# Attention block on eight cores: row maxima of two heads in one instruction, cross value products as four 64x64 tiles, new instruction orders

### Which function is being tuned?

```python
x = x + attn(layernorm(x))             # self-attention, 16 heads of width 16
x = x + xattn(layernorm(x), context)   # cross-attention, 16 heads of width 64
x = x + ffn(layernorm(x))              # entmax-gated low-rank mixture

# attn
scores = einsum('bhqd,bhkd->bhqk', q, k) * scale
scores = scores.at[:, :, 0, -1].set(NEG); scores = scores.at[:, :, -1, 0].set(NEG)
weights = softmax(scores, axis=-1)
out = einsum('bhqk,bhkd->bhqd', weights, v) ...  @ Wo.T

# xattn
k, v = split(context @ w_kv)           # per head
out = softmax(q @ k.T * SCALE) @ v     # then out @ w_out + b_out, times tanh(gate)
```

### What does the change do?

Three things are changed. MX units hold a pair of heads instead of one head: two matmuls, on partitions 0 to 63 and 64 to 127, write the two banks of a duo (two neighbouring banks), and one maximum instruction reads both, so 64 units become 32. The B units use only the two 64x64 diagonal blocks of a pair's `vd` in place of the whole 128x128 block: two pairs make four matmuls, each placed in a quarter of the array, and a unit writes to two banks. So that the four quarters differ, the heads of every second pair are swapped, in the weights on the host and by the column placement `m ^ pp`. The order lists of all engines but the DMA queue's are new.

```diff
-WIDE = ("SL",)
+WIDE = ("SL", "B", "MX")
-MX_UNITS = tuple((j, p, t, m) for j, (pairs, tiles) in enumerate(MAX_GROUPS) for p in pairs for t in tiles for m in range(2))
+MX_UNITS = tuple((j, p, t) for j, (pairs, tiles) in enumerate(MAX_GROUPS) for p in pairs for t in tiles)
...
                 # value_out (B)
-                y = fill(pe, "B", 0, n)
+                fill(pe, "B", 0, n)
+                y = duo("B", 0, n)
                 for pp in range(2):
-                    last = mm(y[:, D * pp:D * pp + D], vd[:, 2 * n + pp, :], xwo[:, 2 * n + pp, :], True, True)
+                    for m in range(2):
+                        r0, c0 = XD * m, SK * (m ^ pp)
+                        last = mm(y[c0:c0 + SK, pp, 0:D], vd[r0:r0 + XD, 2 * n + pp, r0:r0 + SK], xwo[r0:r0 + XD, 2 * n + pp, :],
+                                  True, True, tile_position=(r0, c0))
...
                 # score_max (MX)
-                rows = slice(S_HEAD * m, S_HEAD * m + S_HEAD)
-                mm(fill(pe, "MX", 0, i), st[rows, p, Q_SIDE, tile_tokens(t)], st[rows, p, K_SIDE, :], True, True
-                   ).then_inc(full("MX", 0, i), 1)
+                fill(pe, "MX", 0, i)
+                y = duo("MX", 0, i)
+                for m in range(2):
+                    rows = slice(S_HEAD * m, S_HEAD * m + S_HEAD)
+                    last = mm(y[:, m, :], st[rows, p, Q_SIDE, tile_tokens(t)], st[rows, p, K_SIDE, :], True, True)
+                last.then_inc(full("MX", 0, i), 1)
...
                 # save_value_out (BC)
-                run(b_cat[:, 2 * n:2 * n + 2, :], y.rearrange("p (h f) -> p h f", h=2), ACT.Identity, scale=gate_t[:]
+                run(b_cat[:, 2 * n:2 * n + 2, :], duo("B", 0, n)[:, :, 0:D], ACT.Identity, scale=gate_t[:]
...
                 # reduce_max (MXR)
-                col = len(pairs) * m + p - pairs[0]
+                by_head = mx[:, j % 2, t, 0:2 * len(pairs)].rearrange("p (m n) -> p m n", m=2)[:, :, p - pairs[0]]
-                V.tensor_reduce(mx[:, j % 2, t, col:col + 1], y, axis=AX, op=ALU.max).then_inc(read("MX", 0, i), 1)
+                V.tensor_reduce(by_head, duo("MX", 0, i)[:], axis=AX, op=ALU.max).then_inc(read("MX", 0, i), 1)
...
                 # host
+    heads = np.arange(H).reshape(PAIRS, 2)
+    heads[1::2] = heads[1::2, ::-1]
+    heads = heads.reshape(-1)
+    w_value = w_kv[:, INNER:].reshape(D, H, XD)[:, heads].reshape(D, INNER)
+    w_xout = np.asarray(L0_xattn_w_out).reshape(H, XD, D)[heads].reshape(INNER, D)
```

ScalarE's order up to the eighth exponential, before and after (SE are copies of the stacks, KS, KC, VS2, VC, AW copies for the cross-attention):

```diff
-    ("X1E", 0, 0), ("X1E", 0, 1), ("QKH", 0, 0), ("QKH", 0, 1), ("SE", 0, 0), ("SE", 0, 1), ("QKH", 0, 2), ("KS", 0, 0),
-    ("KC", 0, 0), ("QKH", 0, 3), ("GT", 0, 0), ("NG", 0, 0), ("SE", 0, 2), ("VS2", 0, 0), ("SE", 0, 3), ("SE", 1, 2),
-    ("AW", 0, 0), ("E", 0, 0), ("E", 0, 1), ("NG", 0, 1), ("E", 0, 2), ("E", 0, 3), ("E", 0, 4), ("AW", 0, 1), ("VC", 0, 0),
-    ("E", 0, 5), ("E", 0, 6), ("E", 0, 7), ("SE", 1, 3), ("E", 0, 8), ("AW", 0, 2), ("E", 0, 9), ("NG", 0, 2), ("E", 0, 10),
...
+    ("X1E", 0, 0), ("X1E", 0, 1), ("GT", 0, 0), ("QKH", 0, 0), ("QKH", 0, 1), ("SE", 0, 0), ("SE", 0, 1), ("QKH", 0, 2),
+    ("QKH", 0, 3), ("SE", 0, 2), ("KS", 0, 0), ("NG", 0, 0), ("KC", 0, 0), ("VS2", 0, 0), ("E", 0, 0), ("SE", 0, 3),
+    ("SE", 1, 2), ("E", 0, 1), ("E", 0, 2), ("E", 0, 3), ("NG", 0, 1), ("E", 0, 4), ("AW", 0, 0), ("E", 0, 5), ("E", 0, 6),
+    ("VC", 0, 0), ("AW", 0, 1), ("E", 0, 7), ("E", 0, 8), ("E", 0, 9), ("E", 0, 10), ("BC", 0, 0), ("E", 0, 11),
```

More of the change, by code:

```diff
@@ L103 @@
     ("L1S", 0, 0), ("L1S", 0, 1), ("L1A", 0, 0), ("L1A", 0, 1), ("L1A", 0, 2), ("L1A", 0, 3), ("X1E", 0, 2), ("X1E", 0, 3),
-    ("QKL", 0, 0), ("QKL", 0, 1), ("SE", 1, 0), ("SE", 1, 1), ("VS", 0, 0), ("MXR", 0, 0), ("MXR", 0, 1), ("MXR", 0, 2),
-    ("QKL", 0, 2), ("MXR", 0, 3), ("MXR", 0, 4), ("MXR", 0, 5), ("MXR", 0, 6), ("MXR", 0, 7), ("MXR", 0, 8), ("MXR", 0, 9),
-    ("QKL", 0, 3), ("MXR", 0, 10), ("MXR", 0, 11), ("MXR", 0, 12), ("MXR", 0, 13), ("MXR", 0, 14), ("MXR", 0, 15),
-    ("MXR", 0, 16), ("MXR", 0, 17), ("MXR", 0, 18), ("MXR", 0, 19), ("MXR", 0, 20), ("MXR", 0, 21), ("MXR", 0, 22),
-    ("MXR", 0, 23), ("MXR", 0, 24), ("MXR", 0, 25), ("MXR", 0, 26), ("MXR", 0, 27), ("MXR", 0, 28), ("VS", 0, 1),
-    ("MXR", 0, 29), ("MXR", 0, 30), ("MXR", 0, 31), ("MXR", 0, 32), ("MXR", 0, 33), ("MXR", 0, 34), ("MXR", 0, 35),
-    ("MXR", 0, 36), ("MXR", 0, 37), ("MXR", 0, 38), ("MXR", 0, 39), ("MXR", 0, 40), ("MXR", 0, 41), ("MXR", 0, 42),
-    ("MXR", 0, 43), ("MXR", 0, 44), ("MXR", 0, 45), ("MXR", 0, 46), ("MXR", 0, 47), ("MXR", 0, 48), ("MXR", 0, 49),
-    ("MXR", 0, 50), ("MXR", 0, 51), ("MXR", 0, 52), ("MXR", 0, 53), ("MXR", 0, 54), ("MXR", 0, 55), ("MXR", 0, 56),
-    ("MXR", 0, 57), ("MXR", 0, 58), ("MXR", 0, 59), ("MXR", 0, 60), ("MXR", 0, 61), ("MXR", 0, 62), ("MXR", 0, 63),
[9 rows of a table removed]
+    ("QKL", 0, 0), ("QKL", 0, 1), ("SE", 1, 0), ("SE", 1, 1), ("QKL", 0, 2), ("MXR", 0, 0), ("MXR", 0, 1), ("MXR", 0, 2),
+    ("VS", 0, 0), ("MXR", 0, 3), ("MXR", 0, 4), ("QKL", 0, 3), ("MXR", 0, 5), ("MXR", 0, 6), ("MXR", 0, 7), ("MXR", 0, 8),
+    ("MXR", 0, 9), ("VS", 0, 1), ("MXR", 0, 10), ("MXR", 0, 11), ("MXR", 0, 12), ("MXR", 0, 13), ("MXR", 0, 14),
+    ("MXR", 0, 15), ("MXR", 0, 16), ("MXR", 0, 17), ("MXR", 0, 18), ("MXR", 0, 19), ("MXR", 0, 20), ("MXR", 0, 21),
+    ("MXR", 0, 22), ("MXR", 0, 23), ("MXR", 0, 24), ("MXR", 0, 25), ("MXR", 0, 26), ("MXR", 0, 27), ("MXR", 0, 28),
[9 rows of a table added]
 )
 POOL_ORDER = (
[5 rows of a table removed]
[5 rows of a table added]
     ("R3", 1, 0), ("R3", 1, 1), ("P2", 1, 0),
@@ L565, in value_out @@
                 pe.wait_ge(xwo_loaded, 16)
-                y = fill(pe, "B", 0, n)
+                fill(pe, "B", 0, n)
+                y = duo("B", 0, n)
                 for pp in range(2):
-                    last = mm(y[:, D * pp:D * pp + D], vd[:, 2 * n + pp, :], xwo[:, 2 * n + pp, :], True, True)
+                    for m in range(2):
+                        r0, c0 = XD * m, SK * (m ^ pp)
+                        last = mm(y[c0:c0 + SK, pp, 0:D], vd[r0:r0 + XD, 2 * n + pp, r0:r0 + SK], xwo[r0:r0 + XD, 2 * n + pp, :],
+                                  True, True, tile_position=(r0, c0))
                 last.then_inc(full("B", 0, n), 1)
             def score_max(_, i):
-                _, p, t, m = MX_UNITS[i]
-                if i % (4 * TT) == 0:
+                _, p, t = MX_UNITS[i]
+                if i % (2 * TT) == 0:
                     pe.wait_ge(stack_in[p // 2], 1)
-                rows = slice(S_HEAD * m, S_HEAD * m + S_HEAD)
-                mm(fill(pe, "MX", 0, i), st[rows, p, Q_SIDE, tile_tokens(t)], st[rows, p, K_SIDE, :], True, True
-                   ).then_inc(full("MX", 0, i), 1)
+                fill(pe, "MX", 0, i)
[4 more added lines that the diff above has]
+                last.then_inc(full("MX", 0, i), 1)
             def turn_max(_, j):
@@ L820, in save_value_out @@
                     act.wait_ge(gate_done, 1)
-                y = filled(act, "B", 0, n)
-                run(b_cat[:, 2 * n:2 * n + 2, :], y.rearrange("p (h f) -> p h f", h=2), ACT.Identity, scale=gate_t[:]
+                filled(act, "B", 0, n)
+                run(b_cat[:, 2 * n:2 * n + 2, :], duo("B", 0, n)[:, :, 0:D], ACT.Identity, scale=gate_t[:]
                     ).then_inc(read("B", 0, n), 1)
@@ L1003, in reduce_max @@
             def reduce_max(_, i):
-                j, p, t, m = MX_UNITS[i]
+                j, p, t = MX_UNITS[i]
                 pairs = MAX_GROUPS[j][0]
-                col = len(pairs) * m + p - pairs[0]
-                y = filled(dve, "MX", 0, i)
+                by_head = mx[:, j % 2, t, 0:2 * len(pairs)].rearrange("p (m n) -> p m n", m=2)[:, :, p - pairs[0]]
+                filled(dve, "MX", 0, i)
                 if i == 0:
@@ L1360 @@
     wk = tiled(w_kv[:, :INNER], KT)
+    heads = np.arange(H).reshape(PAIRS, 2)
[3 more added lines that the diff above has]
+    w_xout = np.asarray(L0_xattn_w_out).reshape(H, XD, D)[heads].reshape(INNER, D)
     shared = {"w_qkvo": w_qkvo, "cols": cols, "consts": consts, "select": select.reshape(P, 2 * SIDES * P),
-              "wv": tiled(w_kv[:, INNER:], KT), "wqt": tiled(np.asarray(L0_xattn_w_q).T, PAIRS),
-              "xwo": tiled(np.asarray(L0_xattn_w_out), PAIRS), "late": late}
+              "wv": tiled(w_value, KT), "wqt": tiled(np.asarray(L0_xattn_w_q).T, PAIRS),
+              "xwo": tiled(w_xout, PAIRS), "late": late}
     shared = {name: np.ascontiguousarray(a) for name, a in shared.items()}
```

### What does the profiler show before the change?

The page is one execution under the profiler, slowest core; times in us unless marked ns, Lnnn a source line. Parts: engine busy times, 40 slices in busy tenths (PEclk is TensorE's granted clock), DMA queues, the critical chain, the costliest instruction groups (busy, mean ns, idle before and its releaser), DMA issues.

```text
span 142.2 us, 2444 instructions; the slowest of 8 cores (140.8 to 142.2 us)
## 1 busy us (share of the span) xinstructions
PE 133.9 (94%) x836; PEld 91.9 (65%) x836; DVE 100.3 (71%) x268; ACT 82.2 (58%) x161; POOL 39.9 (28%) x60
## 2 busy tenths in 40 slices
PE   4969999999999999999999999999999999996992
PEld 4747756456653345345458677887888888975970
DVE  0382699899989997595003579999998889985022
ACT  3013612859787899999998455538354304923700
POOL 8250000005507000004600447863548213010000
PEclk9999999999999999999999999999999999999999
DMA  3999999800000000000000000000000000000103
GB/s 91 222 325 299 341 339 347 308 6 0 1 7 2 0 2 2 5 0 1 1 5 0 0 0 0 2 5 2 0 0 0 2 0 5 0 0 0 42 0 111
DMA packets 2780, 8.79 MB, mean 62 GB/s; under 512 B 572, under 2 KB 1348, under 8 KB 2128
## 3 DMA queue, kind: packets, MB, share of 16 engines
q1 hardware_dynamic: 2480, 8.55, 18.5%
q10 hardware_dynamic: 288, 0.08, 0.3%
HBM read 8.07 MB, written 0.52 MB: 60 GB/s over the span
## 4 chain that ended last, share of the span: by engine, by line
PE 70%; DVE 14%; issue 6%; DMA 3%; POOL 2%; ACT 1%; POOLq 1%; DVEq 0%; ACTq 0%
PE duo L462 64%; PE duo L473 7%; DMA res<-in_x 3%; DVE xn L946 2%; DVE stat L936 1%; DVE stat L952 1%; POOL rstd L1209 1%; DVE en L929 1%; DVE kd L1058 1%; DVE kd L1028 1%; ACT v_all L777 1%; POOL rstd L1216 1%; DVE mv L938 1%; POOLq L193 1%; POOL en_v L1297 1%
## 5 line engine op out<-in xcount | busy, mean ns | idle before, releaser
L1013 DVE TENSOR_REDUCE mx<-duo 128x1 f32<-128x512 f32 x64 | 39.7, 682 | 3.5 <-PE duo L462 3.2
L777 ACT ACTIVATE probs<-duo 128x512 f32<-128x512 f32 (+1 forms) x52 | 27.3, 597 | 3.9 <-PE duo L462 2.2
L462 PE MATMUL duo<-st 64*128 64x512 f32 (+1 forms) x144 | 22.9, 407 | 0.0
L462 PEld LDWEIGHTS duo<-st 64*128 64x128 f32 x144 | 11.5, 184 | 14.1 <-issue 13.2
L462 PE MATMUL duo<-probs,v_all 128*32 128x512 f32 (+1 forms) x120 | 16.0, 514 | 0.0
L777 ACT ACTIVATE wv<-duo 128x512 f32<-128x512 f32 x20 | 11.5, 612 | 1.5 <-PE duo L462 1.0
L462 PE MATMUL duo<-a_cat,x1t_hi 128*128 128x512 f32 x32 | 10.8, 419 | 0.0
L1293 POOL TENSOR_TENSOR probs<-probs,cst 128x512 f32<-128x512 f32 x8 | 8.4, 1056 | 3.7 <-DVE cst L1053 3.7
L1209 POOL TENSOR_TENSOR rstd<-var,powers 128x1 f32<-128x1 f32 x8 | 4.5, 563 | 16.5 <-DVE var L942 16.4
L777 ACT ACTIVATE o_t<-duo 128x256 f32<-128x256 f32 (+1 forms) x9 | 4.3, 485 | 7.6 <-PE duo L473 6.0
L462 PE MATMUL duo<-o_t 128*128 128x256 f32 x32 | 8.0, 389 | 0.0
(11 more groups left out here) (157 smaller groups left out, 273.1 us busy)
## 6 DMA issues: line engine op xcount, KB each, us to landing
late<-in_late SPq DMA_DIRECT2D x1, 1680.0 KB, 21.3
ctxwk<-in_ctx_wk SPq DMA_DIRECT2D x1, 1088.0 KB, 9.9
wqt<-in_wqt SPq DMA_DIRECT2D x1, 1024.0 KB, 12.0
wv<-in_wv SPq DMA_DIRECT2D x1, 1024.0 KB, 14.5
xwo<-in_xwo SPq DMA_DIRECT2D x1, 1024.0 KB, 18.2
res<-in_x SPq DMA_DIRECT2D x2, 256.0 KB, 5.1
o_t<-in_w_qkvo SPq DMA_DIRECT2D x2, 256.0 KB, 6.2
w_vo<-in_w_qkvo SPq DMA_DIRECT2D x1, 512.0 KB, 11.2
```

The source lines that it names most:

```text
L462: return nc.tensor.matmul(dst, lhs, rhs, start=start, stop=stop, **kw)
L777: return nc.scalar.activation(dst, src, f, **kw)
L1013: V.tensor_reduce(mx[:, j % 2, t, col:col + 1], y, axis=AX, op=ALU.max).then_inc(read("MX", 0, i), 1)
```

### How long did it take before?

| | us |
|---|---|
| median of 3 runs | 144.13 |
| the profiled execution | 143.95 |
| its span on the slowest core | 142.2 |
| TensorE busy | 133.9 |
| VectorE busy | 100.3 |
| ScalarE busy | 82.2 |
| GpSimd busy | 39.9 |

### What happened to the run time?

The kernel now needs 1.5% more time.

The kernel became slightly slower: 145.31 and 146.74 us against 143.62 and 144.13 us before, a ratio of 1.0146 (95% interval 1.0096 to 1.0196). By their median, over the eight cores of one profiled execution each, the span went from 141.45 to 142.55 us.

A forecast was written before the change was run, and what follows sets the result against it. It took VectorE to bound the kernel up to about 50 us and ScalarE from 49 us on. Its gains were judged to end the last exponential 3.5 us earlier: 144.1 - 3.5 = about 140.6 us, range 137.6 to 143.4.

The forecast's parts named there:

- The 3.5 us of the forecast: Self-attention: the last exponential should end about 3.5 us earlier, taking the kernel from 144.1 to about 140.6 us.
- VectorE as the limit up to 50 us: Up to about 50 us VectorE is nearly always busy with row maxima, 6.56 and 6.37 of 7 us in two slices.
- 2.3 us of VectorE saved by the merged maximum: Row maxima: one instruction over two banks takes an estimated 1.14 us instead of 1.21; 32 save about 2.3 us.
- run dry from 49 us on: From 49 us on ScalarE is full with the exponentials, 6.90 and 7.00 of 7 us, and VectorE lacks work.
- TensorE "mostly waits for banks": Up to the exponentials' end TensorE shows as busy throughout, with modelled ends, but was said mostly to wait for banks.
- the 2 us of the value products: Value products: four side-by-side tiles should halve 4.3 us of TensorE, 2 us less, mostly off the path.
- ScalarE's idle time would be filled: Exponentials start ahead of two stack copies, so ScalarE's idle 2.87 and 1.39 us in two slices is filled earlier.
- The transfer of the maxima behind the loads: Before the first exponential: loads hold the DMA queues until about 28 us, so it cannot move by the whole 5.9 us.
- The strongest other way: Scores and maxima: TensorE waits for bank pairs, 0.1 us of starving for each of 32, giving 147.3 us; slower 0.06.
- The 60 us behind keep their length: After 82 us: the same work in nearly the same order, so these 60 us should stay unchanged.

### Why was the prediction wrong?

It forecast 140.6 us, 3.5 us faster; the kernel got 1.5% slower by its times and 1.1 us by the median span of the cores. The main cause: the new orders brought the first exponential forward by moving other work behind it, and there this work took as much time as had been gained. From ScalarE's first copy of queries and keys, the first exponential came 18.1 us later instead of 20.9 us (2.75 us gained), but from it to the seventeenth went 17.69 us instead of 14.76 us (2.93 us lost). In that stretch ScalarE had 15.13 us of work instead of 12.39 us, and TensorE showed no gap in either kernel. Averaged over the eight cores and counted from that copy, the kernel got 1.2 us longer: 0.6 us is a wait for the transfer of the maxima, 0.4 us lies ahead of the last exponential besides, and 0.2 us behind it. The 3.5 us of the forecast were a judgement between the gains that it lists, not their sum.

- **VectorE as the limit up to 50 us: wrong.** The prediction read it from a busy share of over 90%. With maxima over half the keys, some 16 us less on VectorE, the new kernel did not get faster (142.9 against 142.55 us), nor did the old one by more than 0.35 us (141.6 us, 141.7 us with whole maxima beside it). VectorE was busy since TensorE kept handing it scores, but others set the pace. It does not run dry from 49 us on either, as the prediction says: its row there shows 6.44 of 7 us, and only that from 70 us on 1.27 us.
- **2.3 us of VectorE saved by the merged maximum: hardly on the path.** The profiles show 1.7 us (38.0 instead of 39.7 us of VectorE). Taken back alone, it cost about 0.4 us up to the last exponential.
- **TensorE "mostly waits for banks": wrong.** In the kernel before, the trace puts 0.4 us of the weight loads' waits between 14 and 84 us down to maxima and 0.8 us to exponentials. The prediction put the 2 us of the value products mostly off the path. The saving was well sized (2.6 instead of 4.3 us of TensorE), and it was worth about 1.1 us up to the last exponential: with the maximum and the products taken back, in the new orders, the last exponential ended 69.0 us behind the first copy, with the maximum alone 67.8 us. In the stretch that got longer, one unit of products that takes 0.47 us more of TensorE made it 0.34 us longer.
- **ScalarE's idle time would be filled: the step that failed most.** From the first copy to the last exponential ScalarE's idle time was 13.4 us before (67.00 - 53.60) and 12.8 us after (67.41 - 54.63), while its busy time in that stretch grew by 1.0 us. The prediction did say that the copies would then run later, but put no price on it, nor on the work of TensorE that was moved along. An idle slice of ScalarE is not free time when the work that could fill it has to come from a TensorE that shows no gap in the same slice. (Three stack copies, not two, stood between the first negated maximum and the first exponential, at 26.89, 30.51 and 31.52 us; the new order puts one ahead of that maximum and two behind that exponential.)
- **The transfer of the maxima behind the loads: named, not priced.** The prediction noted that loads hold the queues until about 28 us, but not that an earlier first exponential would wait for them. On four of eight cores TensorE, which goes through its list in order, stood still for 0.67 to 1.20 us. With the last two loads put behind that transfer, the wait was gone, and the span from the first copy of queries and keys was 130.8 to 131.3 us instead of 130.8 to 132.3 us.
- **The strongest other way: right in its side, wrong in its means as far as was tested.** It had TensorE wait for pairs of banks, since a maximum now holds two and releases them together. The trace does put 3.6 us of the weight loads' waits between 14 and 84 us down to maxima, instead of 0.4 us. But all these waits together are the same, 28.3 us before and 28.4 us after on one core. With halved maxima, which free the pairs sooner, those for maxima fell to 0.8 us, the sum stayed (28.6 us) and nothing was gained.
- **The 60 us behind keep their length: nearly.** On cores without the wait for the transfer, the last exponential came 0.4 us later from the first copy, and about 0.3 us more were lost behind it. The new order there is no loss of its own: with the old one put back behind the new self-attention, 0.5 us more went by behind the last exponential, and the span was 143.3 us.

The instructions themselves were a gain. With them taken back and the new orders kept, the kernel took 144.0 us by the median span, 1.45 us more. They could not pay for the new orders, which without them stand 2.3 us above the kernel before run beside them (141.7 us). The Trainium skill, in "Perfetto Trace Analysis" under "Identifying the Most-Contended Engine", says that for TensorE the matmul busy share is not a good measure of how close a kernel is to its roofline, the best that the engine could do. The trace agrees in that the number, 94% before and 93% after, decided nothing; taking work away from one engine after the other did: 16 us off VectorE gained nothing, while 10 us off ScalarE, 5 us off TensorE and both together (estimates) shortened the stretch of the exponentials by 1.1, 0.65 and 2.9 us. What stays open is how the 0.7 to 0.85 us that remain without the wait for the transfer divide between the fixed order of TensorE, the moved copies and the second part: the old orders were not tried with the cheaper instructions.

### What carries over to other kernels?

An engine with a busy share of 90% need not be the limit: halve its work in one run before paying for a change that relieves it. When the engines that feed each other are nearly full, starting one kind of work earlier can merely let other work on the same engines run later; count the work of each engine on both sides of the point that is moved. A step that is moved ahead also needs its inputs earlier, so look at what else stands in the queue of its transfer.

### What did the runs show of the hardware?

At a change of matmul shape the next weight load waits. In the kernel before, from 43 to 49 us, groups of six 64-row score matmuls and of eight 32-column value matmuls alternate, and the first weight load behind each change waits for nothing that the profile shows ("issue"):

```profile
44.71 0.53 PEld L462 LDWEIGHTS duo<-st 64*128 64x128 f32 x6 [0.84 <-issue]
...
45.60 0.16 PEld L462 LDWEIGHTS duo<-probs,v_all 128*32 128x32 f32 x8 [0.36 <-issue]
```

Of the weight loads' waits between 14 and 84 us, those that are put down to nothing fell by 6.4 us from the kernel before to the one after, while those for exponentials and maxima rose by 5.1 us (before, then after):

```profile
PEld duo L462 <- issue: 24.2, 58, 0.8
PEld duo L462 <- ACT probs L777: 0.8, 3, 0.3
PEld duo L462 <- DVE mx L1013: 0.4, 1, 0.4
```

```profile
PEld duo L452 <- issue: 17.8, 46, 0.8
PEld duo L452 <- ACT probs L774: 2.7, 6, 0.8
PEld duo L452 <- DVE mx L1010: 2.0, 3, 0.8
PEld duo L463 <- DVE mx L1010: 1.6, 2, 0.8
```

The loads did not wait longer for that. Single waits keep the lengths of 0.84 and 0.36 us, whatever they are put down to, and on one core that is read in all three kernels all waits add up to 28.3 us before, 28.4 us after and 28.6 us with maxima over half the keys, where those for maxima turn back into waits for nothing:

```profile
PEld duo L452 <- issue: 19.6, 48, 0.8
...
PEld duo L463 <- issue: 2.7, 7, 0.8
PEld duo L463 <- DVE mx L1010: 0.8, 1, 0.8
```

The Trainium skill, in "TensorEngine Tiling (Array Packing)" under "Key Properties", says that changing the tiling mode drains the engine. The trace agrees as far as these waits of 0.36 and 0.84 us at each change go; no run here tells the drain from the streaming that the load also waits for, and TensorE's matmuls, whose ends are modelled, show no gap there.

Four 64x64 tiles run side by side: eight small matmuls, each recorded with 0.40 us in the mean, took 0.66 us together where four of 128x128 had taken 1.13 us, in the kernel before and in the new orders with the products as whole blocks.
